# Attention scores from 32-row strips of one copy of the queries, two units issued together, and an order table for each engine

## The chip, the cores and the metric

One core of a Trainium2 chip runs the whole program in one launch. The metric is device time in microseconds: the median of 3 runs before is 7111.17 us (7107.66 to 7112.36). TensorE (PE) multiplies matrices into PSUM banks, VectorE (DVE) and ScalarE (ACT) do elementwise work and reductions, GpSimd (POOL) does two kinds of copy with a product, and SyncE (SP) issues all DMAs.

## What is computed

For each of 32 images of 56 x 56 tokens with 32 channels:

```python
# layer 0, twice (t = 0: plain windows; t = 1: windows shifted by 3, with a mask of 0 / -100)
h = layer_norm(x); h = windows(h, 7)               # 64 windows of 49 tokens
q, k, v = h @ wqkv + b                             # 4 heads of 8
x = x + softmax(q @ k.T * 8**-0.5 + mask) @ v @ wp + bp
x = x + gelu(layer_norm(x) @ w1 + b1) @ w2 + b2    # 32 -> 128 -> 32
# layer 1 on all 3136 tokens
t = layer_norm(x)
q, k = elu(t @ wq.T + bq) + 1, elu(t @ wk.T + bk) + 1   # 16 heads of 32, linear attention with cos/sin weights
x = x + (q·kv / (q·sum k + 1e-5)) @ wd.T + bd
x = x + two_best_of_8_experts(layer_norm(x))       # softmax router, 32 -> 32 experts
```

## The kernel before

**Layout.** An image lies as four groups of 14 rows: group g owns partitions 32g to 32g+31, one partition a channel. A half j of a group is 7 rows, 392 tokens, 8 windows.

**Two streams of steps.** `window_steps()` is the list of 93 steps of layer 0 (load; then for t = 0, 1: center, norm, scale, qk, v, the score steps, tail, proj, center, norm, scale, hidden, ffn), `linear_steps()` the list of 153 steps of layer 1 (norm, parts, 30 key steps, state, for each half query, denom, rparts, spread, mix, then norm, six gate steps that choose the experts, expert steps, out, store). Image 0 runs its window steps alone. For images 1 to 31 the window steps of image i are merged with the linear steps of image i-1: the table `AFTER` says how many linear steps follow each window step. The linear steps of image 31 run alone at the end. Every engine walks the same merged list in `run` and issues its own share of each step, so a step's place in the list is its place in each engine's queue, and semaphores hold the engines together. SP has its own loop: the image's load, 24 copies after "parts" (`place_split`), 16 copies after the second norm's "scale" (`place_copies`), the store.

**Scores.** For each (t, j) there are 8 units u: unit u is group g = u % 4, windows 4v to 4v+3 with v = u // 4, in bank u % 2. In step ("scores", t, j, u) PE makes the four score products of unit u (49 queries by 4 heads x 49 keys, in two column halves of the array, 64 columns each), transposes the exponentials of unit u-2 (L696) and, in the steps 6 and 10, multiplies four units' transposed exponentials with the values ("o"). DVE takes the maximum of unit u (L1149) and subtracts it into `pr` (L1151, `d_ready`); ACT takes the exponential of unit u-1 (L941) and copies out the transposes of unit u-2 (L944). Before it writes a bank, PE waits in `w_claim` for whoever read the bank last: for the scores of unit u that is the subtraction of unit u-2.

**One group out of four.** The score product contracts over all 128 partitions. `qs` holds four copies of the queries, one a group, each with the other groups' rows set to zero by `C("qscale")` (L934, four activations a qk step), and `kbd` (made by POOL) holds the keys of all groups, spread by head. Masked windows (t = 1) get one more product of the mask's factors `maskq` and `maskk` on top of the same bank area, right behind the window's own product. `hs`, the hidden layer of the ffn, lies on `qs[:, 0]`.

All products of float32 operands appear in the profile as two matmuls and two weight loads; transposes and bfloat16 products as one.

Of the kernel before, what the change touches and what calls it, by code (L numbers as in the profile page):

```python
# [219 lines left out]
def linear_fills():  # L220

    f, ring = [], 0
    for s in linear_steps():
# [40 lines left out]
        elif s[0] == "store":  # L264
# [5 lines left out]
AFTER = (3, 1, 0, 1, 2, 1, 0, 1, 0, 3, 1, 0, 2, 2, 2, 2, 2, 0, 2, 4, 2, 1, 1, 2, 0, 3, 5, 1, 0, 1, 1, 3, 1, 0, 2, 2, 1,  # L270
         0, 1, 0, 3, 0, 0, 3, 2, 4, 3, 2, 1, 2, 0, 2, 0, 1, 0, 4, 5, 4, 0, 2, 1, 3, 1, 4, 8, 3, 1, 1, 1, 0, 1, 4, 0, 7,
         0, 1, 4, 3, 1, 1, 1, 0, 2, 0, 1, 2, 1, 0, 3, 4, 0, 0, 0)


def merged_steps():

    left, body = iter(linear_steps()), []
    for s, n in zip(window_steps(), AFTER):
        body.append(("W", s))
        body += [("L", next(left)) for _ in range(n)]  # L280
    return body


def build(nc, x, weights, consts, out):
# [4 lines left out]
    with ctx:  # L289
# [26 lines left out]
        qs = sb("qs", [128, 2, GROUPS, HALF])  # L316
# [5 lines left out]
        pr = sb("pr", [PAIRQ, 3, 2 * HEADS * WTOK])  # L322
# [3 lines left out]
        hs = qs[:, 0, :, :]  # L326
# [30 lines left out]
        qbias = sb("qbias", [128, 2, GROUPS])  # L357
# [23 lines left out]
        packs_early, packs_late = sem("packs_early"), sem("packs_late")  # L381
        setup_pe, setup_dve = sem("setup_pe"), sem("setup_dve")
# [113 lines left out]
        def run(eng, window, linear):  # L496
# [3 lines left out]
            for i in range(1, IMAGES):  # L500
                for phase, s in merged_steps():
# [26 lines left out]
        def _(sp):  # L528
# [5 lines left out]
            sp.dma_start(wts[:, 0:W_EARLY], weights[:, 0:W_EARLY]).then_inc(packs_early, 16)  # L534
            sp.dma_start(wts[:, W_EARLY:], weights[:, W_EARLY:W_KEPT]).then_inc(packs_late, 16)
# [48 lines left out]
        def _(pe):  # L584
# [21 lines left out]
            pe.wait_ge(bias_placed, 16 * PARTS)  # L606
            ident = C("ident")

            def window(n, s):
# [58 lines left out]
                elif kind == "scores":  # L668
                    _, t, j, u = s
                    if u < UNITS:  # L670

                        v, g = u // GROUPS, u % GROUPS
# [3 lines left out]
                        bank = w_claim(pe, n, ("s", t, j, u))  # L676
                        for pp in range(2):
                            for m in range(2):
                                wc = 4 * v + 2 * pp + m
                                dst = bank[64 * m:64 * m + WTOK, pp * HEADS * WTOK:(pp + 1) * HEADS * WTOK]  # L680
                                low, right = g == GROUPS - 1 and j == 1, wc == WCOLS - 1
                                cut = t == 1 and (low or right)
                                last = mm(dst, qs[:, j, g, wc * WTOK:(wc + 1) * WTOK], kbd[:, j, wc, :, :], stop=not cut)
                                if cut:

                                    kindno = {(True, False): 0, (False, True): 1, (True, True): 2}[(low, right)]
                                    last = mm(dst, C("maskq")[:, kindno * WTOK:(kindno + 1) * WTOK],
                                              C("maskk")[:, kindno * HEADS * WTOK:(kindno + 1) * HEADS * WTOK],
                                              start=False)
                        last.then_inc(w_fill(("s", t, j, u)), 1)  # L690
                    if 2 <= u < UNITS + 2:
# [3 lines left out]
                        for k in range(4):  # L695
                            last = nc.tensor.transpose(bank[0:2 * WTOK, k * 128:k * 128 + PAIRQ],  # L696
                                                       pr[:, (u - 2) % 3, k * 2 * WTOK:(k + 1) * 2 * WTOK], ident[0:PAIRQ, 0:PAIRQ])
# [41 lines left out]
                elif kind == "ffn":  # L739
# [5 lines left out]
                    last.then_inc(w_fill(("y", t, j)), 1)  # L745

# [146 lines left out]
            run(pe, window, linear)  # L893

        @block.scalar
        def _(act):
# [10 lines left out]
            def window(n, s):  # L907
# [22 lines left out]
                elif kind == "qk":  # L930
                    _, t, j = s
                    bank = w_filled(act, n, ("q", t, j))
                    for g in range(GROUPS):
# [528 lines left out]
```

## Time and profile before

| what | value |
|---|---|
| median of 3 runs | 7111.17 us |
| profiled execution, its own time | 7110.95 us |
| its span, first to last instruction | 7109.1 us |
| mean granted TensorE clock (share of full speed) | 0.978 |
| busy: PE, DVE, ACT, POOL | 6392.3, 4673.5, 3723.4, 411.7 us |

The profiled execution lies 0.2 us under the median, and 1.9 us of it lie outside the span. The span is made of the setup (the window steps begin at 49.7 us), image 0 alone (to 193.8), 31 merged images of about 217.6 us each, and the last linear steps. A busy PE is one with a matmul in flight; a matmul's end is modelled, so what PE needs for a stream of them is read from the starts.

### The profile page before, as it was taken

To read this page: it belongs to the slowest core of one execution; us is meant where nothing else is said; L and a number is where in the kernel's file an instruction comes from. 1 tells how busy PE (TensorE), PEld (TensorE's weight loads), DVE (VectorE), ACT (ScalarE), POOL (GpSimd) and SP (SyncE) were. 2 spreads that over 40 slices of the span, in tenths; PEclk is the share of its full clock that TensorE was granted. 3 is DMA by queue.
4 is the path that set the end of the run, shared out by engine and by line. 5 is a ranking of instruction groups with operands and counts; after the bars stand their busy time and mean duration, and the time that the engine had idled before them with its cause. 6 is when DMAs were issued, how large, how long until landed. Compare 5 with 4: busy or idle time off the path is not lost.

```text
span 7109.1 us, 137202 instructions
## 1 busy us (share of the span) xinstructions
PE 6392.3 (90%) x57524; PEld 3371.2 (47%) x57524; DVE 4673.5 (66%) x9656; ACT 3723.4 (52%) x7105; POOL 411.7 (6%) x164
## 2 busy tenths in 40 slices
PE   6989999999899999999988998999999989999896
PEld 4444444444444444444444444444444444444442
DVE  4666667666666666666666766666666667666665
ACT  3555555555555555455555555555555455555553
POOL 0000000000000000000000000000000000000000
PEclk9999999999999999999999999999999999999998
DMA  1000000000000000000000000000000000000000
GB/s 45 8 22 22 21 15 14 15 22 22 19 13 13 22 22 22 12 11 22 22 22 16 16 13 22 22 21 11 12 22 22 22 15 17 13 22 22 18 11 21
DMA packets 93089, 131.08 MB, mean 18 GB/s; under 512 B 22080, under 2 KB 75456, under 8 KB 91968
## 3 DMA queue, kind: packets, MB, share of 16 engines
q1 hardware_dynamic: 92480, 122.30, 6.8%
q8 instruction: 463, 7.59, 0.5%
q14 instruction: 146, 1.20, 0.1%
HBM read 19.45 MB, written 12.85 MB: 5 GB/s over the span
## 4 chain that ended last, share of the span: by engine, by line
PE 71%; DVE 18%; ACT 6%; issue 2%; SPq 1%; DMA 1%; DVEq 0%; ACTq 0%
PE lbank L586 35%; PE wbank L586 30%; PE wbank L696 6%; DVE vbd L1138 2%; SPq L553 1%; DVE qf L1230 1%; ACT pts L944 1%; DVE pr L1151 1%; DVE qf L1240 1%; ACT ex L981 1%; DVE mx L1149 1%; DMA xsb<-lxparts 1%; DVE qf L1266 1%; ACT xw L916 1%; DVE lxh L1173 1%
## 5 line engine op out<-in xcount | busy, mean ns | idle before, releaser
L944 ACT ACTIVATE pts<-wbank 98x392 f32<-98x392 f32 x1024 | 506.8, 495 | 791.8 <-PE wbank L696 782.4
L586 PE MATMUL wbank<-kbd,qs 128*49 128x196 f32 x8192 | 896.8, 343 | 17.0 <-DVE pr L1151 16.7
L941 ACT ACTIVATE pr<-pr 113x392 f32<-113x392 f32 x1024 | 539.6, 527 | 558.3 <-DVE pr L1151 555.0
L1240 DVE TENSOR_TENSOR qf<-qf,lbank 128x392 f32<-128x392 f32 x1024 | 535.0, 559 | 402.2 <-PE lbank L586 385.5
L1149 DVE TENSOR_REDUCE mx<-wbank 113x8 f32<-113x392 f32 x1024 | 574.9, 561 | 318.9 <-PE wbank L586 303.6
L1216 DVE SCALAR_TENSOR_TENSOR kf<-ex,lbank 112x512 f32<-112x512 f32 x896 | 578.3, 684 | 254.1 <-ACT ex L974 250.8
L1023 POOL TENSOR_TENSOR kbd<-ks,cst 128x1568 f32<-128x1568 f32 x128 | 359.0, 2826 | 6427.7 <-DVE ks L1130 6427.7
L586 PEld LDWEIGHTS wbank<-kbd,qs 128*49 128x49 f32 x8192 | 494.6, 126 | 457.8 <-issue 325.4
L981 ACT ACTIVATE ex<-lbank,cst 128x392 f32<-128x392 f32 x1024 | 560.5, 588 | 275.4 <-PE lbank L586 269.0
L974 ACT ACTIVATE ex<-lbank,cst 112x512 f32<-112x512 f32 x896 | 569.7, 683 | 206.2 <-PE lbank L586 206.0
L1230 DVE SCALAR_TENSOR_TENSOR qf<-ex,lbank 128x392 f32<-128x392 f32 x1024 | 540.7, 560 | 195.9 <-ACT ex L981 180.9
L586 PE MATMUL wbank<-xh,wts 128*128 128x392 f32 x1536 | 577.5, 512 | 96.8 <-DVE xh L1121 67.7
L696 PE MATMUL wbank<-cst,pr 113*98 113x113 f32 x4096 | 617.9, 275 | 34.0 <-ACT pts L944 34.0
L1151 DVE TENSOR_TENSOR pr<-wbank,mx 113x392 f32<-113x392 f32 x1024 | 580.2, 567 | 35.3
L696 PEld LDWEIGHTS wbank<-cst,pr 113*98 113x98 f32 x4096 | 399.9, 130 | 359.8 <-issue 269.0
L586 PE MATMUL lbank<-lxparts,headsel 128*128 128x392 bf16 x2048 | 458.9, 334 | 71.5 <-DVE lxparts L1200 42.5
L586 PE MATMUL lbank<-kf,xs 112*64 112x512 f32 x1792 | 483.9, 618 | 0.7 <-DVE kf L1216 0.7
L586 PEld LDWEIGHTS wbank<-xh,wts 128*128 128x128 f32 x1536 | 279.3, 192 | 347.4 <-DVE xh L1121 107.0
L586 PE MATMUL lbank<-qf,ms 128*64 128x392 f32 x2048 | 393.6, 505 | 5.8 <-DVE qf L1240 1.6
L934 ACT ACTIVATE qs<-wbank,qbias,cst 128x392 f32<-128x392 f32 x512 | 305.3, 677 | 165.7 <-PE wbank L586 165.6
L586 PE MATMUL lbank<-xsa,wsa 128*128 128x392 bf16 x1024 | 342.2, 334 | 55.4 <-DVE qf L1230 46.3
L586 PE MATMUL lbank<-wsa,xsa 128*112 128x512 bf16 x896 | 348.7, 389 | 37.4 <-DMA xsb<-lxparts 37.4
(160 smaller groups left out, 9259.1 us busy)
## 6 DMA issues: line engine op xcount, KB each, us to landing
qf<-lxh SPq DMA_DIRECT2D x512, 98.0 KB, 2.2
xsa<-lxparts SPq DMA_DIRECT2D x512, 49.0 KB, 1.9
xin<-x_dram SPq DMA_DIRECT2D x32, 392.0 KB, 4.6
xsb<-lxparts SPq DMA_DIRECT2D x256, 49.0 KB, 1.9
out_dram<-yo SPq DMA_DIRECT2D x32, 392.0 KB, 3.2
qf<-weights_dram SPq DMA_DIRECT2D x1, 1600.0 KB, 10.6
qf<-consts_dram SPq DMA_DIRECT2D x1, 1536.0 KB, 14.0
cst<-consts_dram SPq DMA_DIRECT2D x1, 1434.0 KB, 10.7
```

The source lines that it names most:

```text
L586: return nc.tensor.matmul(dst, lhsT, rhs, start=start, stop=stop)
L696: last = nc.tensor.transpose(bank[0:2 * WTOK, k * 128:k * 128 + PAIRQ], pr[:, (u - 2) % 3, k * 2 * WTOK:(k + 1) * 2 * WTOK], ident[0:PAIRQ ...
L941: nc.scalar.activation(pr[:, (u - 1) % 3, :], pr[:, (u - 1) % 3, :], ACT.Exp).then_inc(p_ready, 1)
L944: nc.scalar.activation(pts[:, (u - 2) % PTS_SLOTS, :, :, :].rearrange("p a b (m q) -> p (a b) m q", m=2), bank[0:2 * WTOK, :].rearrange("p ...
L974: nc.scalar.activation(ex[0:TILE, s[1] % 3, :], bank[0:TILE, :], ACT.Exp, bias=C("minus1", TILE)).then_inc(e_ready, 1)
L981: nc.scalar.activation(ex[:, u % 3, 0:HALF], bank[:, 0:HALF], ACT.Exp, bias=C("minus1")).then_inc(e_ready, 1)
L1023: nc.gpsimd.tensor_tensor(kbd[:, j, :, :, :], ks[:, j, :].rearrange("p (w q) -> p w q", q=WTOK).unsqueeze(2).broadcast_to(wide), C("headma ...
L1149: V.tensor_reduce(mx[:, u % 2, :], sc, AX_X, ALU.max).then_inc(mx_ready, 1)
L1151: V.tensor_tensor(pr[:, u % 3, :].rearrange("p (a k) -> p a k", k=WTOK), sc, mx[:, u % 2, :].unsqueeze(2).broadcast_to([PAIRQ, 2 * HEADS, ...
L1216: V.scalar_tensor_tensor(out=kf[:, k % 4, :], in0=ex[0:TILE, k % 3, :], scalar=1.0, in1=lbank[lplace[("zk", k)][0]][0:TILE, :], op0=ALU.mi ...
L1230: V.scalar_tensor_tensor(out=qf[:, u, :], in0=ex[:, u % 3, 0:HALF], scalar=1.0, in1=lbank[lplace[("zq", j, u)][0]][:, 0:HALF], op0=ALU.min ...
L1240: V.tensor_tensor(qf[:, u, :], qf[:, u, :], bank[:, 0:HALF], ALU.mult).then_inc(qn_ready, 1)
```

## The change

The change has three parts. First, `qs` keeps one copy of the queries, all groups at once, scaled by one number (one activation a qk step in place of four), and a score product takes only the 32 partitions of its group: `qs[rows]` against `kbd[rows]`, a strip of 32 rows and 64 columns of the array. Mask factors are placed on all four strips by three small DMAs in the setup, which wait for the early packs and stand ahead of the late packs in SP's queue. Second, an even score step issues two units, u and u+1, in neighbouring strips and in the two banks, window pair by window pair; an odd step issues none. The mask products of a window pair follow its four score products. `pr` has four slots in place of three, and `hs` is a tile of its own. Third, PE, ACT and DVE each have a table of their own for where the linear steps stand.

```diff
-def merged_steps():
+def merged_steps(after=AFTER_PE):
...
-        qs = sb("qs", [128, 2, GROUPS, HALF])
+        qs = sb("qs", [128, 2, HALF])
...
-        hs = qs[:, 0, :, :]
+        hs = sb("hs", [128, GROUPS, HALF])
...
+            sp.wait_ge(packs_early, 32)
+            a, b = CONSTS.at["maskq"][0], CONSTS.at["maskk"][0] + CONSTS.at["maskk"][1]
+            for g in range(1, GROUPS):
+                sp.dma_start(cst[32 * g:32 * g + 4, a:b], consts[0:4, a:b]).then_inc(masks_placed, 16)
             sp.dma_start(wts[:, W_EARLY:], weights[:, W_EARLY:W_KEPT]).then_inc(packs_late, 16)
...
-                    if u < UNITS:
+                    if u < UNITS and u % 2 == 0:
...
+                        scores_of_pair(n, t, j, u)
...
+            def scores_of_pair(n, t, j, u):
+                v, banks, last = u // GROUPS, [w_claim(pe, n, ("s", t, j, u + i)) for i in range(2)], [None, None]
+                for pp in range(2):
+                    todo = []
+                    for i in range(2):
+                        g = u % GROUPS + i
+                        rows = slice(32 * g, 32 * g + 32)
+                        for m in range(2):
+                            wc = 4 * v + 2 * pp + m
+                            dst = banks[i][64 * m:64 * m + WTOK, pp * HEADS * WTOK:(pp + 1) * HEADS * WTOK]
+                            low, right = g == GROUPS - 1 and j == 1, wc == WCOLS - 1
+                            cut = t == 1 and (low or right)
+                            last[i] = mm(dst, qs[rows, j, wc * WTOK:(wc + 1) * WTOK], kbd[rows, j, wc, :, :], stop=not cut)
+                            if cut:
+                                todo.append((i, dst, rows, {(True, False): 0, (False, True): 1, (True, True): 2}[(low, right)]))
+                    for i, dst, rows, kindno in todo:
+                        last[i] = mm(dst, C("maskq")[rows, kindno * WTOK:(kindno + 1) * WTOK],
+                                     C("maskk")[rows, kindno * HEADS * WTOK:(kindno + 1) * HEADS * WTOK], start=False)
+                for i in range(2):
+                    last[i].then_inc(w_fill(("s", t, j, u + i)), 1)
...
-                    for g in range(GROUPS):
-                        last = nc.scalar.activation(qs[:, j, g, :], bank[:, 0:HALF], ACT.Identity, bias=qbias[:, t, g:g + 1],
...
+                    nc.scalar.activation(qs[:, j, :], bank[:, 0:HALF], ACT.Identity, bias=qbias[:, t, 0:1], scale=DH ** -0.5).then_inc(qs_ready, 1)
...
-            run(dve, window, linear)
+            run(dve, window, linear, AFTER_DVE)
```

What the tables move is seen in the queues. PE, the last score phase (t = 1, j = 1), before: `kbd,qs` are scores (x4 is one unit), `cst,pr` the transposes, `yt`, `xl` and `lrs` steps of layer 1.

```order
L586 MATMUL lbank<-qf,ms 64x392 x4
L586 MATMUL wbank<-kbd,qs 49x196 x8
L586 MATMUL lbank<-yt,cst 128x392 x2
L586 MATMUL wbank<-kbd,qs 49x196 x4
L696 MATMUL wbank<-cst,pr 98x113 x4
L586 MATMUL lbank<-xl,cst 128x392 x2
L586 MATMUL lbank<-lrs,cst 128x392 x2
```

The same place of PE after the change; `wbank<-cst` are mask products.

```order
L597 MATMUL wbank<-kbd,qs 49x196 x8
L597 MATMUL lbank<-qf,ms 64x392 x4
L597 MATMUL lbank<-yt,cst 128x392 x2
L597 MATMUL wbank<-kbd,qs 49x196 x4
L597 MATMUL wbank<-cst 49x196 x2
L597 MATMUL wbank<-kbd,qs 49x196 x4
L597 MATMUL wbank<-cst 49x196 x2
L692 MATMUL wbank<-cst,pr 98x113 x4
L597 MATMUL lbank<-xl,cst 128x392 x2
L692 MATMUL wbank<-cst,pr 98x113 x4
L597 MATMUL wbank<-kbd,qs 49x196 x8
```

The last product of "spread" (`qf,ms`) moved from ahead of the phase to behind its first pair, the norm's second product (`lrs`) to a later place, and units 2 and 3 stand together, with their masks behind each window pair.

DVE, the end of the choice of experts in that phase before: `gates` and `gparts` are its last operations, L1149 and L1151 the maximum and the subtraction of two score units, `gtb` the copies that the experts wait for.

```order
L1320 TENSOR_TENSOR gates<-gates,gparts 112x224
L1321 CAST gparts<-gates 112x7x32
L1322 TENSOR_TENSOR gparts<-gates,gparts 112x7x32
L1149 TENSOR_REDUCE mx<-wbank 113x8
L1151 TENSOR_TENSOR pr<-wbank,mx 113x392
```

The middle of the same chain of DVE after the change: `ot` is the window attention's last product with the inverse sums, `xw` the sum behind its projection.

```order
L1318 TENSOR_TENSOR gm<-gm 112x28
L1123 TENSOR_TENSOR ot<-wbank,rz 128x196
L1320 TENSOR_TENSOR gl<-gl,gm 112x224
L1321 TENSOR_TENSOR gl<-gl,cst 112x224
L1322 TENSOR_REDUCE gm<-gl 112x28
L1323 TENSOR_TENSOR gl<-gl,gm 112x224
L1179 SCALAR_TENSOR_TENSOR xw<-wbank,bias,xw 128x392
L1326 TENSOR_SCALAR gm<-gm 112x28
L1327 RECIPROCAL gm<-gm 112x28
```

The chain moved from between the score units (three of the eight stood behind it) to behind the last unit, and is cut there by the window's own operations; the 16 expert products follow it.

DVE at the head of an image before: `lxparts` are the "parts" of layer 1's tokens, `xh` the window norm's "scale".

```order
L1187 TENSOR_TENSOR lxparts<-lrs,lxparts 128x392
L1121 SCALAR_TENSOR_TENSOR xh<-wbank,wts,rs 128x8x49
L1126 COPY xh<-xh 128x8x49
L1181 CAST lxparts<-lxh 128x392
L1183 TENSOR_TENSOR lrs<-lxh,lxparts 128x392
```

The same place after the change.

```order
L1196 CAST lxparts<-lxh 128x392
L1198 TENSOR_TENSOR lrs<-lxh,lxparts 128x392
L1200 CAST lxparts<-lrs 128x392
L1202 TENSOR_TENSOR lxparts<-lrs,lxparts 128x392
L1136 SCALAR_TENSOR_TENSOR xh<-wbank,wts,rs 128x8x49
L1141 COPY xh<-xh 128x8x49
```

Both halves of "parts" now stand ahead of the first window "scale"; before, the first scale stood between them.

## Rows read from the trace of the kernel before

**Rows 1.** The page's part 1: busy time, share of the span and instructions of each engine.
```profile
PE 6392.3 (90%) x57524; PEld 3371.2 (47%) x57524; DVE 4673.5 (66%) x9656; ACT 3723.4 (52%) x7105; POOL 411.7 (6%) x164
```

**Rows 2.** Windows A:B: us, then busy of PE, PEld, DVE, ACT, POOL; PEclk; DMA.
```profile
70.00:202.00 132.00, 112.34 (x1219) 67.70 (x1216) 52.98 (x107) 70.27 (x138) 7.25 (x3) 0.91 0.02 4
202.00:6900.00 6698.00, 6109.50 (x55290) 3227.84 (x55291) 4467.27 (x9235) 3578.87 (x6837) 396.98 (x154) 0.98 0.07 18
```

**Rows 3.** Windows: one merged image cut into eight stretches, six shown, and their sum.
```profile
3242.51:3263.84 21.33, 16.93 (x83) 10.49 (x84) 15.44 (x38) 15.08 (x27) 5.61 (x2) 1.00 0.13 31
3263.84:3295.75 31.91, 31.91 (x339) 15.82 (x337) 22.56 (x41) 20.00 (x40) 0.00 (x0) 1.00 0.08 19
3295.75:3321.93 26.18, 24.84 (x350) 13.35 (x347) 18.48 (x37) 17.06 (x37) 0.00 (x0) 1.00 0.01 2
...
3368.61:3403.96 35.35, 33.33 (x370) 15.99 (x371) 25.12 (x51) 14.36 (x31) 0.00 (x0) 1.00 0.01 2
3403.96:3440.19 36.23, 29.32 (x340) 17.65 (x336) 25.03 (x56) 12.30 (x27) 0.00 (x0) 0.91 0.20 46
3440.19:3460.11 19.92, 18.37 (x99) 9.81 (x99) 8.04 (x15) 10.81 (x18) 0.00 (x0) 1.00 0.14 40
sum 217.60, PE 198.18 PEld 104.61 DVE 145.00 ACT 116.20 POOL 12.86; mean PE 24.77 PEld 13.08 DVE 18.13 ACT 14.53 POOL 1.61
```

**Rows 4.** Groups by line and shape: out<-in, count | busy us, mean ns | idle before.
```profile
L586 PE MATMUL wbank<-kbd,qs 128*49 128x196 f32 x8192 | 896.8, 343 | 17.0 <-DVE pr L1151 16.7
...
L1151 DVE TENSOR_TENSOR pr<-wbank,mx 113x392 f32<-113x392 f32 x1024 | 580.2, 567 | 35.3
...
L1149 DVE TENSOR_REDUCE mx<-wbank 113x8 f32<-113x392 f32 x1024 | 574.9, 561 | 318.9 <-PE wbank L586 303.6
...
L934 ACT ACTIVATE qs<-wbank,qbias,cst 128x392 f32<-128x392 f32 x512 | 305.3, 677 | 165.7 <-PE wbank L586 165.6
...
L1266 DVE TENSOR_TENSOR qf<-qf,lbank 128x392 f32<-128x392 f32 x512 | 262.5, 557 | 47.8 <-PE lbank L586 47.7
...
L586 PE MATMUL wbank<-cst 128*49 128x196 f32 x960 | 199.2, 369 | 0.0
```

**Rows 5.** Timeline of PE in the last score phase: start us, us, work [idle before].
```profile
3403.96 1.50 PE L586 MATMUL wbank<-kbd,qs 128*49 128x196 f32 x16
...
3406.90 0.87 PE L586 MATMUL wbank<-kbd,qs 128*49 128x196 f32 x8
3407.70 0.59 PE L696 MATMUL wbank<-cst,pr 113*98 113x113 f32 x4
```

**Rows 6.** Timeline of PE: two score units of the masked half, each to its transposes.
```profile
3377.18 0.87 PE L586 MATMUL wbank<-kbd,qs 128*49 128x196 f32 x8
...
3378.31 0.59 PE L696 MATMUL wbank<-cst,pr 113*98 113x113 f32 x4
...
3411.13 0.55 PE L586 MATMUL wbank<-kbd,qs 128*49 128x196 f32 x4
...
3412.64 0.59 PE L696 MATMUL wbank<-cst,pr 113*98 113x113 f32 x4
```

**Rows 7.** Timeline where the routing weights are made, PE and the DMA queue.
```profile
3416.54 11.19 SPq L560 DMA_DIRECT2D qf<-lxh  x16
3416.57 1.56 PE L586 MATMUL lbank<-wts,lxh 128*112 128x32 f32 x14 [1.68 <-DVE lxh L1173]
...
3427.37 0.52 PE L586 MATMUL lbank<-identb,gparts 112*96 112x112 bf16 x7 [2.40 <-DVE gparts L1322]
```

**Rows 8.** Timeline of PE: full-array products, products on four row strips, four column strips.
```profile
9.51 3.57 PE L586 MATMUL wbank<-wts 128*128 128x1 f32 x16 [9.51 <-DMA wts<-weights_dram]
...
39.41 1.93 PE L586 MATMUL lbank<-qf 32*128 32x32 f32 x32 [24.02 <-DVEq L1079]
...
3385.35 0.86 PE L586 MATMUL wbank<-pts,headone 98*32 98x196 f32 x16
```

**Rows 9.** Timeline of the setup: the first instruction that needed the late packs.
```profile
22.18 2.62 DVE L1061 MEMSET vbd<- 98x3072 f32 x1 [6.53 <-DMA qf<-consts_dram]
```

More of the change, by code:

```diff
@@ L355, in build @@
         yo = sb("yo", [TILE, GROUPS, TILES * CH])
-        qbias = sb("qbias", [128, 2, GROUPS])
+        qbias = sb("qbias", [128, 2, 1])
         bias = sb("bias", [128, 2, 6])
@@ L381, in build @@
         packs_early, packs_late = sem("packs_early"), sem("packs_late")
+        masks_placed = sem("masks_placed")
         setup_pe, setup_dve = sem("setup_pe"), sem("setup_dve")
@@ L494, in l_fill, with run @@
             return l_full[lplace[name][0]]
-        def run(eng, window, linear):
+        def run(eng, window, linear, after):
             for s in window_steps():
@@ L500, in run @@
             for i in range(1, IMAGES):
-                for phase, s in merged_steps():
+                for phase, s in merged_steps(after):
                     if phase == "W":
@@ L606, in _ @@
             pe.wait_ge(bias_placed, 16 * PARTS)
+            pe.wait_ge(masks_placed, 16 * (GROUPS - 1))
             ident = C("ident")
@@ L675, in window @@
                             pe.wait_ge(kbd_ready, nth(n, 4, 2 * t + j))
[L676 to L690, printed above, removed]
+                        scores_of_pair(n, t, j, u)
                     if 2 <= u < UNITS + 2:
@@ L891, in linear @@
                         last.then_inc(l_fill(("store", half)), 1)
-            run(pe, window, linear)
+            run(pe, window, linear, AFTER_PE)
         @block.scalar
@@ L932, in window @@
                     bank = w_filled(act, n, ("q", t, j))
-                    for g in range(GROUPS):
-                        last = nc.scalar.activation(qs[:, j, g, :], bank[:, 0:HALF], ACT.Identity, bias=qbias[:, t, g:g + 1],
-                                                    scale=C("qscale")[:, g:g + 1])
-                    last.then_inc(qs_ready, 1)
+                    nc.scalar.activation(qs[:, j, :], bank[:, 0:HALF], ACT.Identity, bias=qbias[:, t, 0:1], scale=DH ** -0.5).then_inc(qs_ready, 1)
                 elif kind == "scores":
@@ L940, in window @@
                         act.wait_ge(d_ready, nth(n, 32, 16 * t + 8 * j + u - 1))
-                        nc.scalar.activation(pr[:, (u - 1) % 3, :], pr[:, (u - 1) % 3, :], ACT.Exp).then_inc(p_ready, 1)
+                        nc.scalar.activation(pr[:, (u - 1) % 4, :], pr[:, (u - 1) % 4, :], ACT.Exp).then_inc(p_ready, 1)
                     if 2 <= u < UNITS + 2:
@@ L1000, in linear @@
                             bank[0:TILE, 0:c * 128].rearrange("p (c g d) -> p c g d", c=c, g=GROUPS), ACT.Copy).then_inc(yo_ready, 1)
-            run(act, window, linear)
+            run(act, window, linear, AFTER_ACT)
         @block.gpsimd
@@ L1028, in linear @@
                 pass
-            run(pool, window, linear)
+            run(pool, window, linear, AFTER_PE)
         @block.vector
@@ L1048, in _ @@
                 step(V.tensor_tensor(bias[:, t, 0:1], p[:, 0:1], W(f"bq{t}"), ALU.add))
-                V.tensor_scalar(qbias[:, t, :], C("qscale"), bias[:, t, 0:1], None, ALU.mult)
+                V.tensor_scalar(qbias[:, t, :], bias[:, t, 0:1], DH ** -0.5, None, ALU.mult)
                 V.tensor_tensor(bias[:, t, 1:2], p[:, 1:2], W(f"bk{t}"), ALU.add)
```

21 lines of the change are left out of this document (13 added, 8 removed).

## The prediction

> **What bounds the kernel now.** I first read the page's busy times: PE is busy 90% of the span, DVE 66%, ACT 52% [rows 1]. Shares are averages, so next come two windows. While images are merged, PE is busy 6109.5 of 6698 us, DVE 4467 and ACT 3579, at a granted clock of 0.98; while image 0 runs alone, PE is busy 112 of 132 us and DVE 53 [rows 2]. Then one merged image of 217.6 us, cut at its phases: PE 198.2, DVE 145.0, ACT 116.2 [rows 3]. In the first score phase (31.9 us) PE has no idle time at all; in the last (36.2 us) it idles 6.9 us and its clock is 0.91; in the head of the image (21.3 us) it idles 4.4. So PE's work sets most of an image, and 19.4 us of waits add to it. With 31 merged images, 1 us an image is 31 us.
>
> **The score products.** A unit is four products, eight matmuls of 196 columns. Two units in a row take 1.50 us from the first start to the last end [rows 5]; the mean length of a matmul is 0.343 [rows 4], so the 16 start within 1.16 us. They start in pairs (the two column halves), so eight pairs, seven steps, 0.166 us a step. A unit is 4 x 0.166 = 0.66, and 32 units an image 21.2 us of PE. The change offers four products at once on four different parts of the array: two row strips by two column halves. If all four run together, a pair of units costs what one unit did and an image saves 10.6 us.
>
> Do strips run together? Three rows of other products say so [rows 8]. Sixteen full-array matmuls of one column took 3.57 us, 0.22 each. Thirty-two matmuls on four 32-row strips, their weights as wide, took 1.93, 0.06 each or 0.24 a group of four: four strips in about the time of one. And 16 matmuls of 196 columns on four column strips took 0.86: with one length of 0.34 off, three steps of 0.17 for groups of four, the same step as the scores' pairs now. None of these has long columns on row strips, so the bounds are 0 (strips take turns) and 10.6 us; I take 10.6, since both of its halves, strips at once and four at once, stand in rows.
>
> The Trainium skill speaks against the full gain: "TensorE: Matmul & The Clock Gate", Part 3 on packing small matmuls, states 3.07x, not 4x, measured for four row tiles of 32 rows with 512 columns. As an estimate from that page a group of four would take 0.166 x 4 / 3.07 = 0.22 us and the scores save about 7 us an image; the column strips above show no such loss.
>
> **Masks.** Without a mask a unit reaches its transposes after 0.80 us (3406.90 to 3407.70) [rows 5]; with one mask product after 1.13, with four after 1.51 [rows 6]. So they cost 0.33 and 0.71. An image has seven units of the first kind and two of the second (u = 3 and 7 of t = 1, j = 1): 3.7 us at full clock. After the change masks of a window pair sit on different strips or halves and run together: 14 groups of 0.166, 2.3 us. Saved 1.4. (Their whole 199.2 us [rows 4] is 6.2 an image, more than 3.7 as overlaps count twice there and part runs at half clock.)
>
> **Changes of strip shape.** From a unit's start to its transposes are 0.80 us, of which 0.66 are its steps: 0.13 goes when the array's partition changes. Counted in the two programs' PE queues, such changes fall from 3917 to 3866, so nothing there: -0.2 us an image.
>
> **Clock.** In the last score phase the clock is 0.91 [rows 3]; on two levels, 1.2 and 2.4 GHz, that is 6.5 us at the lower, behind the waits for the choice of experts [rows 7]. It costs at most 3.3 us. That choice now stands elsewhere, but leaves waits too; I take back 1, bounds -1 to 3.
>
> **Work off the path.** ACT loses 384 activations of 0.596 us (305.3 / 512) [rows 4], 7.2 us an image; ACT is busy 116 of 217.6, so this buys nothing by itself. The extra `pr` slot and the separate `hs` cost no instruction.
>
> **Waits that come.** An even score step needs both banks, so PE stands until DVE has subtracted the unit right before; so far it needed only the one before that. From the start of a pair to the next possible pair: 0.50 to the last start, 0.34 for its length, then two maxima and two subtractions (0.561 and 0.567 each [rows 4]), 2.26, and small hand-overs: 3.2 us. PE must find 2.5 us of other work in between, and DVE must not have other work ahead. I go through the stretches of [rows 3] with the new order.
>
> Head (21.3 us): DVE now does both "parts" before the first window scale, so that the qk step waits about 1.6 longer; the copies to the key steps leave earlier and their wait shrinks by about 1. With less idle behind, 21.2. First score phase (31.9, no idle): work falls by 2.65; behind the first pair a key product stands ahead of unit 0 on DVE, 0.7 of new wait: 30.0. DVE's 22.6 fit in that. Second (26.2): work falls by 2.65, but nine query steps stand on DVE ahead of the last normalise for which "proj" waits, and one query step waits for DVE behind the last unit: 25.5. The next two stretches (not shown, 46.7 by difference from the sum) keep their norms and waits: 46.2. Third score phase (35.3): work falls by 2.65 and 0.7 for two masked pairs, 1.5 of the spread moves to the next phase, waits on spread's products stay: 30.2. Last phase and ffn together (56.1): work falls by 2.65 and 0.7, 1.5 comes in. The choice of experts took DVE from 3418.13 to 3427.37, 9.2 us, with PE waiting 1.68 ahead and 2.40 behind it [rows 7]. Now PE first finishes its pairs, each with 0 to 1 us of wait as little linear work is left between them, then waits about 2 in the window's centers for the rest of the chain, and then 16 expert products of 0.557 [rows 4], 8.9 us, stand on DVE together with the two scales of the window's norm. PE has about 5 us less work there than DVE, and waits. I get 53. SP's 16 copies of 11.2 us [rows 7] start when the second norm is done, about 14 us before the first expert step, and are hidden as now; so are its 24 copies up to the key steps.
>
> Sum of the stretches: 21.2 + 30.0 + 25.5 + 46.2 + 30.2 + 53 = 206.1, that is 11.5 less than 217.6. In terms: 10.6 + 1.4 + 0.2 + 1 of work and clock, 1.7 of new waits. 31 x 11.5 = 356 us.
>
> **Outside the merged images.** Image 0: a pair every 3.2 us where units now come at 1.32 plus the "o" products; the tail after the last pair is shorter, which evens it; masks save 1.4, v waits 1: -2. Setup: SP now waits for the early packs (9.51 [rows 8]) before it issues the late ones, for which DVE waited until 22.18 [rows 9]. The late bytes then move without the early ones beside them: +3, bounds 0 and +9. Together +1.
>
> 7111 - 356 + 1 = 6756; I predict **6755 us**. The sum is made against the profiled execution (7110.95), 0.2 us under the median.
>
> **Rivals.** (A) Likeliest, as above, 6680 to 6840: chance 0.55. (B) Strips overlap less: a step of four takes 0.22, nearly what a group of four row strips took [rows 8], so that 64 groups an image return 64 x 0.054 = 3.5 us, 107 in all: 6862. Against it: that group had weights of 128 columns, here they have 49. Chance 0.10. (The 3.07x of the skill's page on TensorE would come to the same.) (C) The per-engine tables also take out waits: if the 8.4 us that PE idles in the last two stretches halve instead of growing to about 10, 5 us an image go, 155 us: 6600. For it: three separate tables let DVE run ahead where one could not. Chance 0.15. (D) The pair's wait for both subtractions costs more, 0.5 us at each of the 12 places inside phases: 6 us an image, +186: 6941. For it: PE has under 2.5 us of work between the last phase's pairs. Chance 0.10. (E) Slower: the same wait, where DVE's linear products (0.56 to 0.68 each) stand ahead of both units: with 1.5 us a place, 18 an image against 11.5 saved, 31 x 6.5 = 202: 7310. It decides from 0.96 us a place (11.5 / 12). Chance 0.05. (F) The change doesn't do what it says: row strips take turns, the pair takes 1.33 as now, only masks and clock remain, less the new waits: about 7110, either side. Chance 0.05.
>
> **Numbers.** Faster by over 0.2% (A to D) 0.90; within 0.2%, about what a measurement of this kernel can tell from no change, 0.02; slower (E, most of F) 0.08. The range takes in A, B and the near ends of C and D: 6590 to 6890.
>
> **What would show it.** In the profile after: two units of 16 matmuls in about 0.84 us where now 1.50, groups of four starts 0.166 apart (F: 0.33; B: 0.22); PE busy near 186 us an image; ACT's query activation 128 times; the period near 206; "PE <- DVE `pr`", 16.7 us in all now [rows 4], grown to 100 or more, above 370 in E; the wait for `gparts` smaller than 2.4 a time; first window step near 53 us. I would be wrong through the waits: my walk by stretches holds to 1 us each at best, and eight of them make the range.

## The result and the profile after

The change is faster: 6665.45 us (median of 4 runs, 6661.23 to 6673.87) against 7109.41 us (4 runs of before, 7105.49 to 7112.36), ratio 0.9377, 95% interval 0.9361 to 0.9394. The prediction was 6755 us; the time lies inside its range and 90 us under its value. Three errors made that: the merged images won more than forecast, image 0 and the setup lost more. The errors have opposite signs, so the total came 28 us nearer to the forecast by luck.

The page's part 1 after, to set beside [rows 1]:

```profile
PE 6012.5 (90%) x57524; PEld 3092.4 (46%) x57524; DVE 4612.6 (69%) x9656; ACT 3483.1 (52%) x6721; POOL 411.8 (6%) x164
```

Windows of before, cut where images start: image 0, the thirty images from the second start to the last, and the rest (columns as in [rows 2]).

```profile
49.72:193.79 144.07, 121.83 (x1279) 74.79 (x1279) 60.12 (x127) 74.75 (x143) 12.85 (x5) 0.92 0.02 4
193.79:6727.95 6534.16, 5955.15 (x53881) 3148.07 (x53881) 4352.29 (x9000) 3486.74 (x6661) 385.76 (x150) 0.98 0.07 18
6727.95:7109.14 381.19, 308.80 (x2314) 142.16 (x2313) 233.85 (x473) 161.83 (x303) 11.22 (x4) 0.93 0.07 18
```

The same three windows after.

```profile
54.62:222.35 167.73, 134.05 (x1279) 80.57 (x1280) 59.19 (x127) 66.12 (x131) 12.85 (x5) 0.73 0.01 3
222.35:6295.99 6073.64, 5579.52 (x53881) 2875.47 (x53881) 4294.51 (x9000) 3262.41 (x6301) 385.88 (x150) 0.98 0.08 19
6295.99:6659.42 363.43, 292.40 (x2314) 130.18 (x2313) 231.85 (x473) 154.50 (x291) 11.23 (x4) 0.94 0.08 19
```

The spans differ by 449.7 us: the setup grew by 4.9, image 0 by 23.7, thirty images shrank by 460.5 (15.4 each: 217.8 to 202.5), the rest by 17.8. Of the 15.4, PE's busy time gave 12.5 (5955.15 to 5579.52, by 30) and PE's idle time 2.8 (579.0 to 494.1). The clock column already shows something odd: image 0 ran at 0.73 where it ran at 0.92.

One merged image after (202.57 us), cut at the same places as [rows 3], here all eight stretches.

```profile
4674.72:4696.07 21.35, 17.37 (x85) 10.64 (x84) 16.11 (x40) 11.51 (x21) 5.61 (x2) 1.00 0.15 37
4696.07:4725.79 29.72, 29.57 (x335) 13.20 (x334) 21.61 (x39) 20.60 (x39) 0.00 (x0) 1.00 0.07 17
4725.79:4749.48 23.69, 22.64 (x353) 11.82 (x351) 18.05 (x37) 17.04 (x37) 0.00 (x0) 1.00 0.01 1
4749.48:4773.64 24.16, 22.78 (x110) 9.13 (x110) 14.89 (x30) 14.48 (x26) 0.00 (x0) 1.00 0.00 1
4773.64:4793.67 20.03, 20.03 (x118) 12.08 (x117) 14.53 (x35) 8.21 (x16) 7.26 (x3) 1.00 0.01 1
4793.67:4824.33 30.66, 27.96 (x362) 13.34 (x361) 24.43 (x52) 14.16 (x31) 0.00 (x0) 1.00 0.01 2
4824.33:4846.91 22.58, 19.06 (x313) 12.46 (x312) 16.01 (x35) 11.74 (x27) 0.00 (x0) 1.00 0.18 43
4846.91:4877.29 30.38, 26.77 (x133) 13.24 (x133) 17.61 (x39) 11.02 (x18) 0.00 (x0) 0.89 0.20 50
```

Groups after, answering [rows 4]: the score products, the one query activation, the mask products.

```profile
L597 PE MATMUL wbank<-kbd,qs 32*49 32x196 f32 x8192 | 481.5, 338 | 47.8 <-DVE pr L1166 36.7
L951 ACT ACTIVATE qs<-wbank,qbias 128x392 f32<-128x392 f32 x128 | 75.3, 588 | 185.9 <-PE wbank L597 185.9
L597 PE MATMUL wbank<-cst 32*49 32x196 f32 x960 | 120.0, 330 | 0.0
```

PE after, in two phases: a plain pair and its transposes, a pair with four mask products, one with two (to set beside [rows 5, 6]).

```profile
3080.71 0.88 PE L597 MATMUL wbank<-kbd,qs 32*49 32x196 f32 x16
3081.53 0.59 PE L692 MATMUL wbank<-cst,pr 113*98 113x113 f32 x4
...
4828.98 0.70 PE L597 MATMUL wbank<-kbd,qs 32*49 32x196 f32 x10
...
4830.46 0.59 PE L692 MATMUL wbank<-cst,pr 113*98 113x113 f32 x4
...
4832.70 0.88 PE L597 MATMUL wbank<-kbd,qs 32*49 32x196 f32 x16
...
4833.85 0.59 PE L692 MATMUL wbank<-cst,pr 113*98 113x113 f32 x4
```

A pair takes 0.88 us where two units took 1.50. Mask products cost 0.66 (1.48 less 0.82) with four of them and 0.33 (1.15 less 0.82) with two.

What PE waited for in the thirty images: one line of before (L586), two of after (us in all, times, longest).

```profile
PE lbank L586 <- DVE gparts L1322: 60.8, 30, 2.4
...
PE wbank L597 <- DVE pr L1166: 24.8, 60, 0.7
PE lbank L597 <- DVE gparts L1337: 9.8, 16, 1.2
```

The wait for `gparts` fell from 60.8 us to 9.8, and the one ahead of the choice of experts, for `lxh`, which took 50.4 before, is gone. The wait for `pr` is 0.8 an image.

Image 0 after, its first pairs on PE, and below it DVE's first wait for the late packs:

```profile
70.12 0.88 PE L597 MATMUL wbank<-kbd,qs 32*49 32x196 f32 x16
74.13 1.56 PE L597 MATMUL wbank<-kbd,qs 32*49 32x196 f32 x16 [3.13 <-DVE pr L1166]
...
78.12 1.56 PE L597 MATMUL wbank<-kbd,qs 32*49 32x196 f32 x16
```

```profile
27.10 2.62 DVE L1076 MEMSET vbd<- 98x3072 f32 x1 [11.73 <-DMA qf<-consts_dram]
```

The second pair takes 1.56 us, not 0.88: after the first pair and a wait of 3.13 us the clock is at 1.2 GHz. The pairs then start 3.99 us apart (74.13, 78.12). DVE waits for the late packs until 27.10, 4.9 later than in [rows 9].

### The profile page after: what moved, and what is told of

Same layout as the page of the kernel before. It is cut to its first block, busy times and chain, and to the rows that moved or that the text cites. A ratio compares the mean times of both kernels' runs of the same rounds, so it can differ in the third digit from the quotient of the medians.

```text
span 6659.4 us, 137396 instructions
## 1 busy us (share of the span) xinstructions
PE 6012.5 (90%) x57524; PEld 3092.4 (46%) x57524; DVE 4612.6 (69%) x9656; ACT 3483.1 (52%) x6721; POOL 411.8 (6%) x164
## 4 chain that ended last, share of the span: by engine, by line
PE 72%; DVE 19%; ACT 5%; issue 2%; DMA 0%; SPq 0%; DVEq 0%; ACTq 0%
PE lbank L597 36%; PE wbank L597 30%; PE wbank L692 6%; DVE pr L1166 2%; DVE mx L1164 2%; DVE qf L1245 2%; DVE vbd L1153 2%; DVE qf L1281 2%; ACT pts L959 1%; ACT xw L934 1%; DVE xl L1179 1%; DVE lrs L1198 1%; DVE lxparts L1202 1%; ACT lrs L984 1%; ACT lrs L986 1%
## 5 line engine op out<-in xcount | busy, mean ns | idle before, releaser
L989 ACT ACTIVATE ex<-lbank,cst 112x512 f32<-112x512 f32 x896 | 583.3, 685 | 327.5 <-PE lbank L597 327.4
L597 PE MATMUL wbank<-xh,wts 128*128 128x392 f32 x1536 | 568.3, 510 | 101.2 <-DVE xh L1136 72.1
L692 PE MATMUL wbank<-cst,pr 113*98 113x113 f32 x4096 | 603.9, 270 | 45.4 <-ACT pts L959 44.6
L597 PE MATMUL wbank<-kbd,qs 32*49 32x196 f32 x8192 | 481.5, 338 | 47.8 <-DVE pr L1166 36.7
L597 PE MATMUL lbank<-lxparts,headsel 128*128 128x392 bf16 x2048 | 453.4, 333 | 55.7 <-DVE lxparts L1215 48.4
L970 ACT ACTIVATE hs<-wbank,bias 128x392 f32<-128x392 f32 x512 | 290.2, 588 | 370.6 <-PE wbank L597 350.2
L597 PE MATMUL lbank<-kf,xs 112*64 112x512 f32 x1792 | 483.3, 618 | 0.7 <-DVE kf L1231 0.7
L597 PEld LDWEIGHTS wbank<-xh,wts 128*128 128x128 f32 x1536 | 284.1, 193 | 329.8 <-DVE xh L1136 101.6
L940 ACT ACTIVATE rs<-wbank 128x392 f32<-128x392 f32 x256 | 123.5, 495 | 523.3 <-PE wbank L597 521.0
L597 PEld LDWEIGHTS wbank<-kbd,qs 32*49 32x49 f32 x8192 | 265.6, 120 | 280.0 <-DVE pr L1166 169.9
L597 PE MATMUL lbank<-qf,ms 128*64 128x392 f32 x2048 | 393.6, 505 | 1.6 <-DVE qf L1255 1.6
L597 PE MATMUL lbank<-xsa,wsa 128*128 128x392 bf16 x1024 | 341.1, 333 | 39.8 <-DVE qf L1245 38.9
```

The lines of the kernel that those rows point to most:

```text
L597: return nc.tensor.matmul(dst, lhsT, rhs, start=start, stop=stop)
L989: nc.scalar.activation(ex[0:TILE, s[1] % 3, :], bank[0:TILE, :], ACT.Exp, bias=C("minus1", TILE)).then_inc(e_ready, 1)
```

## The experiments

Twelve kernels. Seven of the eight ways to combine strips, pairs and tables come together in this table (ratio to before with its interval; image 0 and the mean of thirty images from windows cut as above).

| strips | pairs | tables | us | ratio | image 0 | an image | clock there |
|---|---|---|---|---|---|---|---|
| no | no | no | 7109.41 | 1 | 144.1 | 217.8 | 0.98 |
| no | no | yes | 7105.58 | 0.9991 [0.9981, 1.0] | 140.4 | 217.3 | 0.98 |
| no | yes | yes | 7084.19 | 0.9968 [0.9956, 0.9979] | 162.7 | 216.3 | 0.97 |
| yes | no | no | 7269.91 | 1.0228 [1.021, 1.0246] | 178.2 | 221.7 | 0.94 |
| yes | no | yes | 7531.54 | 1.0591 [1.0549, 1.0633] | 178.7 | 230.0 | 0.91 |
| yes | yes | no | 7579.49 | 1.0655 [1.0637, 1.0673] | 168.1 | 233.0 | 0.91 |
| yes | yes | yes | 6665.45 | 0.9377 [0.9361, 0.9394] | 167.7 | 202.5 | 0.98 |

**Do strips run together, and does it need the order of the pair?** First the pair's sixteen matmuls were issued unit after unit:

```diff
-                for pp in range(2):
-                    for i in range(2):
+                for i in range(2):
+                    for pp in range(2):
```

> The changed kernel with the same sixteen matmuls of a pair in another order: all of unit u first, then all of unit u+1, so that neighbours in the queue are the two column halves of one strip, and two strips meet only once a pair. Tables, pairs, banks and waits stay. Theory (the strips running at once are the gain): a pair takes 1.5 us again in place of 0.88, 16 pairs an image lose 10 us each image, 32 images 320 us: about 6985. Rival (placement and tables are the gain, the strips bring little): within 20 us of the changed kernel, 6665. Between them: the part of the 443 us that the overlap of strips is worth.

Measured 6744.72 us, 0.9486 [0.9472, 0.95]. The edit did not undo what it was meant to undo. PE, image 0, the first pair, and those of its matmuls that had started by 69.55 us:

```profile
69.48 0.89 PE L597 MATMUL wbank<-kbd,qs 32*49 32x196 f32 x16
...
69.48 0.40 PE L597 MATMUL wbank<-kbd,qs 32*49 32x196 f32 x4
```

Sixteen matmuls still take 0.89, though the eight of the second unit stand behind all eight of the first; one unit alone takes 0.87 (the row at 73.34 further down). Four matmuls have started by 69.55, where a unit alone starts two at a time, so the second unit's run beside the first's from the start. Both theories miss; that PE starts work of another strip from behind is the finding. Of the 79 us, 70.6 lie in the thirty images (6144.25 us): PE is busy 105 us longer there and idle 34 shorter, so no wait took them. The clock of the whole span is 0.962 against 0.975, which is 179 us more at 1.2 GHz (0.038 and 0.025 by 0.5, of 6740 and 6659 us); half of that would be enough for them. Why the clock fell more is open.

So the strips themselves were taken out, with pairs and tables kept; the four copies of the queries and ACT's four activations come back with that:

```diff
-   last[i] = mm(dst, qs[rows, j, wc * WTOK:(wc + 1) * WTOK], kbd[rows, j, wc, :, :], stop=not cut)
+   last[i] = mm(dst, qs[:, j, g, wc * WTOK:(wc + 1) * WTOK], kbd[:, j, wc, :, :], stop=not cut)
```

> The changed kernel with its pairs and its three tables, but the score products contract over all 128 partitions again, from four copies of the queries (four ACT activations a qk step; the hidden layer lies on the queries as before). No two products of different groups can then share the array. Theory (strips at once are the gain, tables make room for the pairs): a pair takes 1.5 us in place of 0.88, about 10 us an image, and image 0 is about 20 us shorter as its clock stays up: 6950 to 7010. Rival 1 (the tables with the pairs are the gain): within 30 us of 6665. Rival 2 (longer pairs and ACT's further activations break the placement): over 7100. On the clock of image 0: if it falls for want of rows in the products, it stays at 2.4 GHz here though PE waits at each pair, and image 0 takes 140 to 150 us; if it falls for the pair's wait, image 0 shows 1.2 GHz in the score phases as in the changed kernel, 165 us or more.

Measured 7084.19 us. The first theory is borne out in kind: a pair takes 1.53 us, and 419 us of the gain are gone. It is 74 us over its range: an image costs 13.8 us more, not 10. All of it is PE's own work: PE is busy 200.2 us an image against 186.0, and idle 16.1 against 16.5, so ACT's added activations cost nothing that shows. In image 0 the clock is neither at 2.4 GHz throughout nor as low as after the change (0.88 against 0.73).

```profile
71.42 1.53 PE L597 MATMUL wbank<-kbd,qs 128*49 128x196 f32 x16
```

**Strips without pairs**: one unit a step, under the old table (`AFTER` for all engines), and then the same under the new tables:

```diff
-                    if u < UNITS and u % 2 == 0:
+                    if u < UNITS:
...
-                    for i in range(2):
+                    for i in range(1):
```

> The changed kernel with the one table of before, and one unit a score step as before; what is left of the change is the one copy of the queries, the 32-row strips and the masks on strips. Theory (a strip alone gains nothing, it is the second unit beside it that does): a unit of eight matmuls takes 0.87 us as before, the period stays at 216 to 220 us, and where the clock falls on strips image 0 takes 170 to 180 us: 7120 to 7250. Rival (neighbouring units overlap wherever they stand together, and ACT's 7.2 us an image help): 7000 to 7080.

> One copy of the queries, 32-row strips and the three new tables, but one unit a score step as before: the change without the pairs. Theory (it takes two units side by side to use two strips, and the tables only make room for that): a unit still takes 0.87 us, PE's work an image stays near 199 us and the clock is lower than before on strips: 7050 to 7270. Rival (strips and tables are enough, since units that stand one behind the other overlap by themselves): under 6900.

Measured 7269.91 and 7531.54 us: both slower than before, above the theories' ranges. Windows of the thirty images, old table, then new:

```profile
232.53:6882.53 6650.00, 6159.91 (x53882) 3170.98 (x53881) 4348.53 (x9000) 3268.75 (x6301) 385.56 (x150) 0.94 0.07 17
```

```profile
233.64:7132.36 6898.72, 6458.43 (x53882) 3304.84 (x53881) 4325.42 (x9000) 3285.76 (x6301) 385.75 (x150) 0.91 0.07 17
```

PE's idle time is no longer than before (16.3 and 14.7 us an image, before 19.3), but its busy time has grown to 205.3 and 215.3 us an image, at a clock of 0.94 and 0.91. On two levels 0.91 is 18% of the time at 1.2 GHz. With strips alone the clock fell and nothing was gained; the gain came only with a second strip beside the first. Why the new tables make strips alone slower still stays open.

**Tables alone**: the kernel before with the three tables.

```diff
-            run(dve, window, linear)
+            run(dve, window, linear, AFTER_DVE)
```

> The kernel before with the three new tables and nothing else: four copies of the queries, full-array score products, one unit a step, one ACT activation a group. Theory (the tables take waits out by themselves): the period falls by the 3 to 4 us an image by which the prediction was off, 7109 to about 7000. Rival 1 (the tables only suit pairs): no gain or slower, 7109 to 7250. Rival 2 (the tables carry most of the gain): under 6900.

Measured 7105.58 us, no difference; the theory falls, and of the first rival "no gain" holds. In the profiled execution, 13 us under the median, PE's idle time does fall, by 3.2 us an image (579.0 to 481.7 by 30), but its busy time grows by 2.8 at a clock of 0.98 both times; why, stays open.

**Pairs under the old table**, and under PE's new table for all three engines:

```diff
-            run(dve, window, linear, AFTER_DVE)
+            run(dve, window, linear, AFTER)
```

> The changed kernel, but PE, ACT and DVE all follow the one table of the kernel before. Theory (the prediction's waits were mis-sized because the new tables take waits out): PE's idle time an image goes from 16.5 us to what the prediction's walk gave with the pair's wait, about 20 to 24, period 206 to 210, time 6780 to 6900. Rival 1 (tables matter little, pairs fit anywhere): within 20 us of 6665. Rival 2 (under one table DVE's linear products stand ahead of both units at most of 12 places): 0.5 to 1 us a place, 6850 to 7040. Image 0 has no linear steps and should keep its 167.7 us in every case.

> The changed kernel with PE's new table used by ACT and DVE too. Theory (the gain of the tables is that DVE's and ACT's linear steps stand elsewhere than PE's, so that both subtractions of a pair come early): the waits for the subtractions grow from 48 us to 200 or more and the time to 6850 to 7400, towards the 7579 of the old table. Rival (PE's own order, with its linear work behind the pairs, is what makes room): within 40 us of 6665.

Measured 7579.49 and 7952.1 us (1.1186 [1.117, 1.1203]), both above every range given, and far slower than before. The waits of PE in the thirty images under the old table; then PE's timeline at the longest, and DVE's:

```profile
PE wbank L602 <- DVE pr L1171: 565.8, 210, 9.9
```

```profile
3195.52 1.22 PE L602 MATMUL wbank<-kbd,qs 32*49 32x196 f32 x10 [9.90 <-DVE pr L1171]
```

```profile
3193.91 0.39 DVE L1342 TENSOR_TENSOR gparts<-gates,gparts 112x224 bf16<-112x224 f32 x1
3194.22 0.56 DVE L1169 TENSOR_REDUCE mx<-wbank 113x8 f32<-113x392 f32 x1
3194.81 0.57 DVE L1171 TENSOR_TENSOR pr<-wbank,mx 113x392 f32<-113x392 f32 x1
```

Seven places an image wait for `pr`, 18.9 us together; the longest is where the choice of experts stands on DVE ahead of unit 5's maximum. The single-unit order needed only the subtraction of the unit before that one. The clock there is 0.91, and PE is busy 197.4 us an image against 186.0, which takes another 11.4. So the pair's wait is real and dear, and it is the new tables that keep DVE's long chains off it: 24.8 us remain of 565.8. With PE's table on all engines it is 311.1, and the wait for `xh` 248.4 on top (65.4 in the changed kernel); ACT's and DVE's tables were changed together, so their shares are not told apart:

```profile
PE wbank L597 <- DVE pr L1166: 311.1, 240, 2.7
PE wbank L597 <- DVE xh L1136: 248.4, 90, 4.6
```

**Why is image 0 long?** One unit a step there:

```diff
+                    if u < UNITS and n is FIRST:
+                        scores_of_pair(n, t, j, u, 1)
-                    if u < UNITS and u % 2 == 0:
+                    elif u < UNITS and u % 2 == 0:
```

> The changed kernel, but image 0 alone issues one unit in each score step, as the kernel before did, from strips; images 1 to 31 keep the pairs. Theory (in image 0 the pair's wait for both subtractions leaves PE idle about 3 us a pair, the granted clock falls to its lower level and everything in the phases slows): image 0 goes from 167.7 back to about 144 us, time about 6642. Rival (less PE work, one strip in place of the full array, makes the clock fall whatever the order): image 0 stays at 160 to 168, time 6658 to 6665.

Measured 6677.81 us, 0.9392 [0.9378, 0.9406]; image 0 is 177.5 us, longer still. My theory of the pair's wait falls, its rival holds and was too mild. A window in image 0 of this run, the same window before the change, and two rows of PE's timeline in this run:

```profile
70.00:90.00 20.00, 17.46 (x177) 10.14 (x176) 10.99 (x25) 6.63 (x15) 1.67 (x1) 0.63 0.00 1
...
70.00:90.00 20.00, 17.06 (x288) 10.72 (x285) 12.34 (x24) 11.72 (x26) 0.00 (x0) 1.00 0.01 2
```

```profile
73.34 0.87 PE L597 MATMUL wbank<-kbd,qs 32*49 32x196 f32 x8 [1.95 <-DVE pr L1171]
...
76.51 1.54 PE L597 MATMUL wbank<-kbd,qs 32*49 32x196 f32 x8
```

PE is busy 17.46 of 20 us in the same order of units as before the change, and the clock is 0.63; with full-array products PE was busy 17.06 us, and the clock was 1.00. Next, PE was given products of constants over the full array where it waits in image 0:

```diff
                         scores_of_pair(n, t, j, u)
+                        if n is FIRST:
+                            for _ in range(3 if u == 0 else 1):
+                                mm(lbank[0][:, 0:HALF], C("mean"), wts[:, 0:HALF])
```

> The changed kernel; in image 0 alone PE makes products of constants over the full array, three behind the first pair of a phase and one behind each other pair, into a bank that nobody reads then. They add 24 products of 392 columns, about 0.67 us each at 2.4 GHz, where PE waits for DVE anyway. Theory (image 0 is long because the clock falls to 1.2 GHz, and it falls because its products on strips and the waits leave the array little used): the clock stays up and image 0 goes from 167.7 to 135 to 150 us, the time to 6632 to 6648. Rival (the clock falls all the same, or image 0 is bound by DVE's and ACT's chain a pair): image 0 160 to 180 us, the time 6658 to 6678.

Measured 6653.87 us, 0.9365 [0.9351, 0.9379]; image 0 is 155.2, between the two ranges. The clock now holds in the middle of a phase, where a pair comes every 3.29 us (first two rows), and falls at its end, behind the waits for the last transposes:

```profile
74.98 0.88 PE L597 MATMUL wbank<-kbd,qs 32*49 32x196 f32 x16 [0.95 <-DVE pr L1169]
...
78.27 0.88 PE L597 MATMUL wbank<-kbd,qs 32*49 32x196 f32 x16
...
108.09 1.54 PE L597 MATMUL wbank<-pts,vbd 98*32 98x49 f32 x64 [0.68 <-ACT pts L962]
```

So the ends of phases were filled too, in image 0 and in the last score phase of the merged images, and the mask copies moved behind the late packs:

```diff
+                        if u >= UNITS and (n is FIRST or (t, j) == (1, 1)):
+                            fill(6 * WTOK if u == UNITS else 7 * WTOK)
...
+                        if v == 1 and (n is FIRST or (t, j) == (1, 1)):
+                            fill(HALF)
```

> The changed kernel with two things more. The three mask copies, and SyncE's wait for the early packs, stand behind the late packs in SyncE's queue. And PE makes products of constants over the full array, into a bank that is free at that place, where it waits: in image 0 as in the run before and also behind the last transposes and the last value products of each score phase; in the merged images behind the last transposes and the last value products of the last score phase (294, 343 and 392 columns, about 1.8 us of work an image at 2.4 GHz, where PE waits 0.6, 0.7 and 1.3 us). Theory (the clock falls where products on strips, transposes and waits leave the array little used, and products over the full array hold it): first window step 54.6 to 49.7 us; image 0 from 167.7 to 140 to 148; behind the last score phase of the merged images the about 5.3 us an image at 1.2 GHz go and give back half, 80 us in all: time 6545 to 6590. Rival (the clock falls there whatever stands in the waits, or the filling delays the products behind it): the merged images stay at 202.6 us or get up to 1 us longer, image 0 stays at 155, time 6645 to 6680.

Measured 6604.14 us, 0.9288 [0.9273, 0.9304], 61 us under the given kernel and 50 under the run before, though over the theory's range. The setup is at 49.75 (it gave back the 4.9), image 0 at 144.00 and a clock of 1.00 (windows, then two of PE's waits in the thirty images):

```profile
49.75:193.75 144.00, 124.13 (x1352) 73.34 (x1352) 59.06 (x127) 65.91 (x131) 12.84 (x5) 1.00 0.02 4
193.75:6235.98 6042.23, 5561.84 (x54062) 2846.94 (x54061) 4291.90 (x9000) 3256.62 (x6301) 385.82 (x150) 1.00 0.08 19
```

```profile
PE lbank L597 <- DVE gparts L1347: 34.7, 30, 1.2
PE wbank L597 <- DVE xw L1189: 20.9, 30, 0.7
```

The merged images are at 1.00 too but gained only 1.0 us each (202.5 to 201.4), not 2.6: with PE faster, it waits for DVE where it did not, `gparts` 34.7 in place of 9.8 and `xw` 20.9 in place of 2.8, 1.4 us an image together. The mechanism was right, the size off. Does the clock follow that PE has work, or how much of the array works? The same filling on a corner of 32 by 32:

```diff
-                mm(lbank[3][:, 0:columns], C("mean"), wts[:, 0:columns])
+                mm(lbank[3][0:32, 0:columns], C("mean")[0:32, 0:32], wts[0:32, 0:columns])
```

> The run with filling products (6604 us), with the same number of them, of the same columns and at the same places, but each on one corner of the array: 32 rows by 32 columns in place of 128 by 128. PE is as long busy with them. Theory (the clock follows how much of the array works, so that products on a corner do not hold it): image 0 goes back from 144.0 to 160 to 178 us with 1.2 GHz in its score phases, and the merged images from 201.2 to 202 to 203.5: time 6645 to 6690. Rival (it follows whether PE has a product in flight at all): image 0 stays near 144, the merged images at 201.2, time 6600 to 6612.

Measured 6687.54 us, 0.9409 [0.9395, 0.9423]. Image 0 is 194.5 us, the longest of all, with PE busy 176.75 of it at a clock of 0.68:

```profile
50.11:244.63 194.52, 176.75 (x1351) 88.29 (x1351) 59.15 (x127) 66.17 (x131) 12.85 (x5) 0.68 0.01 3
```

The 194.5 us are even above the theory's 160 to 178. The rival is out: as many products in the same places, 1.00 over the full array and 0.68 on the corner. Last, the end of the program was filled as well, behind the last turn and the last router product:

```diff
+                    for _ in range(10 if n == IMAGES - 1 else 0):
+                        fill(HALF, wbank[3])
...
+                    for _ in range(12 if n == IMAGES - 1 else 0):
+                        fill(HALF, wbank[3])
```

> The run with filling products, and in the last image's linear steps, which run alone, 10 of 392 columns behind its turn (PE waits 7.9 us for a DMA there) and 12 behind the router product (PE waits 9.2 us for the choice of experts). Theory (the 50 us at 1.2 GHz at the end are due to these waits): the end shortens by 5 to 12 us, 6592 to 6600. Rival (the end is bound by DVE's chain, the clock does not count there, or the filling overruns the waits): 6600 to 6608.

Measured 6600.42 us, 0.929 [0.9275, 0.9306]. The end is 364.4 us against 365.1, so the rival holds: the 4 us are within what two medians differ by. Behind the first filling the clock is up (a matmul that took 0.65 us takes 0.38), and the end is hardly shorter; the two fillings took 8.44 and 9.53 us where the waits had been 7.93 and 9.23. What bounds the end is not shown. These two kernels beat both given ones.

## Why the prediction was right and where it failed

**Score products: right.** A pair takes 0.88 us (0.84 forecast), PE's busy time an image is 186.0 (186 forecast). The loss between strips of rival B did not come. The Trainium skill, "TensorE: Matmul & The Clock Gate", Part 3, has 3.07x for four row tiles; the estimate of 0.22 us a step from it would have made this pair 1.0 us (3 x 0.22 + 0.34). These pairs are two row tiles wide and show no such loss, two units in 0.88 us, one in 0.87; no run here has four row tiles with long columns. The same part says that matmuls start strictly in the order of the queue; in the run with units in turn sixteen took 0.89 in the order unit after unit, so here the measurement decides against it.

**Masks: right.** 2 x 0.33 in the first masked phase, 0.66, 0.33 and 0.65 in the second: 2.3 us, as forecast. Changes of strip shape and ACT's 384 activations left no trace of their own; ACT's activation ran 128 times.

**"Waits that come": the step that failed.** The sum had +1.7 us an image; PE's idle time fell by 2.8. By the stretches: 21.35, 29.72, 30.66 and 52.96 (22.58 and 30.38) stand beside 21.2, 30.0, 30.2 and 53, all within 0.5. The miss is in the other two: the second score phase took 23.69 against 25.5, and the two behind it 44.19 (24.16 and 20.03) against 46.2. There I let "proj" wait for nine query steps on DVE, and kept every wait at the norms; PE idled 1.05 and 1.38 us in them, where it had idled 1.34 and 3.19 before. What PE waited for there (L597 is after, L586 before): after, one wait in the second phase and one behind it; before, two of the three waits behind it.

```profile
PE lbank L597 <- DVE qf L1245: 0.8, 1, 0.8
...
PE lbank L597 <- DVE lxparts L1215: 1.3, 1, 1.3
...
PE lbank L586 <- DVE qf L1230: 1.0, 2, 0.8
PE lbank L586 <- DVE lrs L1235: 0.8, 1, 0.8
```

So no wait of "proj" shows, and behind the phase the waits for `qf` and `lrs` went. "PE <- DVE `pr`" was to grow to 100 or more; it is 36.7, of which 24.8 in the merged images. The mechanism of rival E is real under the old table, where PE waited 18.9 us an image for `pr` (E had 18); the new tables hold it to 0.8, where the 100 us forecast would have been about 3.

**Clock and image 0: the other miss.** Forecast -2, measured +23.7: PE's idle time grew by 11.4 us, its busy time by 12.2. I worked image 0 out at 2.4 GHz and took the clock for a matter of waits alone. A pair every 3.2 us was right for a clock that holds (3.29 in the first run with filling), but it was 3.99 here. With full-array products in the waits image 0 is 144.0, against 144.07 before, which is the forecast but for 2 us. Pairs cost there by themselves too, since with full-array pairs it took 162.7; strips one by one took 177.5. No run splits the 23.7 between the two. The clock's own term, 1 us an image, did not come either: in the traced image 0.89 over 30.38 us is 6.7 us at 1.2 GHz, where it was 6.5, and over the thirty images the clock is 0.98 both times. At 1.00 the merged images were worth 1.0 us each.

**Setup:** +4.9 where +3 with bounds 0 and 9 stood; the copies and SyncE's wait ahead of the late packs are the cause, as moving both behind them gave 4.9 back.

So 6756, the sum, less 122 (478.3 in place of 356 in the merged images and the end) plus 25.7 (image 0) plus 1.9 (setup) is 6661, the profiled execution. The strips and the pair were read rightly from [rows 4, 5, 8]; that the tables are worth nothing alone and 914 us under strips and pairs (7579.49 less 6665.45) was not foreseen. The range held, but it was made of errors of 1 us a stretch; image 0's clock was not in it.

## What to carry to other kernels

Products on a part of the array pay when others stand beside them, and the clock is part of their price: read the granted clock of the stretch before and after, and where it falls, fill PE's waits with products over the full array, or keep the products themselves on it. Two units issued together move the wait from the unit before last to the last one; look first at what the other engine has queued ahead of that one, and move it; here the wait would otherwise have eaten the gain twice over. Parts of a change that are worth nothing or less one by one can be worth much together, so try the combinations before throwing a part away.

## What the runs showed of the hardware

- The granted clock fell to 1.2 GHz with PE nearly always busy, when score products took 32-row strips and PE's waits were filled on a corner of 32 by 32: 0.68 over image 0 with PE busy 176.75 of 194.52 us. Full-array products in the same waits gave 1.00. The Trainium skill, "TensorE: Matmul & The Clock Gate", Part 1, says that a monitor sets the clock by how busy PE has been; here it fell where PE was busier than in the run that kept 1.00 (176.75 of 194.52 us, 124.13 of 144.00), so how much of the array the products use counts too.
- Matmuls of another row strip started beside the first strip's though eight others stood ahead of them in PE's queue (0.89 us for sixteen, four started within the first 0.07).
